# Attention half reordered: value products in pairs, first maximum scores spread over the period, three probability buffers

## What was changed

`prob` has three buffers in place of two (columns 0 and 1 share one). On TensorE column 3's value products move into the next period, ahead of column 0's; columns 1 and 2 stand together near the period's end. The scores for the next group's maxima move: those of column 0 from behind the exponent scores of column 2 to behind those of column 1, ahead of G0 and O; those of column 1 to behind O. K0 moves up, G0 and G1 back. ScalarE and VectorE are reordered to suit, the layernorm statistics now behind the first maximum. SyncE's loop is unchanged.

```diff
-RING = ("XT", "G0", "V0", "Q0", "MT23", "K0", "O", "Q1", "K1", "V1", "G1", "MT01")
+RING = ("XT", "V0", "Q0", "K0", "MT23", "G0", "O", "Q1", "K1", "V1", "MT01", "G1")
...
-        prob = sb("prob", [P, 2, HEADS, P])
+        prob = attention.enter_context(nc.sbuf_tensor("prob", [P, 3, HEADS, P], F32))
+        PROB = (0, 0, 1, 2)
...
     VectorE, iteration:
-                if span.follows:
-                    denominators(*before, COLS - 1)
                 if span.next2:
                     input_lo(high("XT"), u)
                 column_max(it, u, COLS - 1)
                 if span.follows:
-                    gate_values(*before, COLS - 1)
+                    gate_values(*before, 2)
                 if span.next2:
                     project_qk("Q0", u, high("Q0"))
+                if span.follows:
+                    denominators(*before, 3)
+                if span.next2:
+                    project_qk("K0", u, high("K0"))
                 denominators(it, u, 0)
+                if span.follows:
+                    gate_values(*before, 3)
+                if span.next1:
+                    column_max(it, u + 1, 0)
                 if span.next3:
                     layernorm_stats(*third)
...
-                if span.next2:
-                    project_qk("K0", u, high("K0"))
                 if span.follows:
                     residual(*before, count("O"))
                 gate_values(it, u, 0)
-                denominators(it, u, 1)
                 if span.next2:
                     project_qk("Q1", u, high("Q1"))
                 if span.next1:
-                    column_max(it, u + 1, 0)
+                    column_max(it, u + 1, 1)
                 if span.next2:
                     project_qk("K1", u, high("K1"))
-                gate_values(it, u, 1)
-                if span.next1:
-                    column_max(it, u + 1, 1)
-                denominators(it, u, 2)
                 if span.next1:
                     column_max(it, u + 1, 2)
+                denominators(it, u, 1)
+                denominators(it, u, 2)
...
-                gate_values(it, u, 2)
+                gate_values(it, u, 1)
     TensorE, iteration:
                 scores_for_max(u, COLS - 1)
-                feature("G0")
+                value("V0")
                 attend_scores(0)
-                value("V0")
...
                 feature("Q0")
+                feature("K0")
+                if span.follows:
+                    attend_last_values()          # column 3 of the group before
                 if span.next1:
                     attend_values(0)
...
                 attend_scores(1)
-                feature("K0")
+                next_scores(0)
+                feature("G0")
                 if span.follows:
                     pe.wait_ge(gated_ready, after(*before, COLS, COLS))
                     bank_free(it, u, "O")
                     output_item(1 - u, ring[:, PAR["O"], :])
-                attend_values(1)
+                next_scores(1)
                 feature("Q1")
 
                 attend_scores(2)
-                next_scores(0)
                 feature("K1")
+                value("V1")
...
-                attend_values(2)
-                next_scores(1)
 
                 attend_scores(3)
-                value("V1")
-                feature("G1")
                 next_scores(2)
                 if span.next1:
...
                     transpose_maxima("MT01", 0)
+                attend_values(1)
+                attend_values(2)
+                feature("G1")
...
-                attend_values(3)
+                    attend_values(3)
```

More of the change, by code:

```diff
@@ L32 @@
 SCALE = float(HD) ** -0.5
-RING = ("XT", "G0", "V0", "Q0", "MT23", "K0", "O", "Q1", "K1", "V1", "G1", "MT01")
+RING = ("XT", "V0", "Q0", "K0", "MT23", "G0", "O", "Q1", "K1", "V1", "MT01", "G1")
 PAR = {item: k % 2 for k, item in enumerate(RING)}
-ACT_READS = ("XT", "G0", "V0", "Q0", "MT23", "K0", "Q1", "K1", "V1", "G1", "MT01")
+ACT_READS = ("XT", "V0", "Q0", "K0", "MT23", "G0", "Q1", "K1", "V1", "MT01", "G1")
 DVE_READS = ("XT", "Q0", "K0", "O", "Q1", "K1")
-PROLOGUE = ("XT'", "Q0'", "K1'", "K0'", "V0", "Q1'", "XT", "G0", "K1", "V1", "G1", "Q0", "K0", "Q1", "MT01")
+PROLOGUE = ("XT'", "Q1'", "Q0'", "K0'", "K1'", "V0", "XT", "G0", "K1", "V1", "Q0", "G1", "K0", "Q1", "MT01")
 class Span:
@@ L286, in _ @@
                 sp.dma_start(stack[3 * HD:STACK_ROWS, u, 1, :, :], minus_ones[:, :]).then_inc(minus_in, 16)
-            sp.wait_ge(ring_dve, dve_read.prologue("Q1'"))
+            sp.wait_ge(ring_dve, dve_read.prologue("K1'"))
             build_stacks(0, 0, STACK_DMAS)
@@ L548, in exponentials @@
                 act.wait_ge(sexp_ready, after(it, u, COLS, c + 1))
-                if not (first and c < 2):
-                    act.wait_ge(pv_ready, after(it, u, COLS, c - 1))
-                nc.scalar.activation(prob[:, c % 2], score_exp, ACT.Exp, scale=SCALE).then_inc(prob_ready, 1)
+                if c == 1 or c == 0 and not first:
+                    act.wait_ge(pv_ready, after(it, u, COLS, (-2, 1)[c]))
+                nc.scalar.activation(prob[:, PROB[c]], score_exp, ACT.Exp, scale=SCALE).then_inc(prob_ready, 1)
             def gates(it, u, c):
@@ L573, in iteration @@
                 if span.follows:
-                    gates(*before, COLS - 1)
+                    gates(*before, 2)
+                if span.next1:
+                    project_v("V0", 1 - u, count("V0"))
+                exponentials(it, u, 0, span.first)
+                if span.next2:
+                    project_qk("Q0", u, count("Q0"))
+                if span.next2:
+                    project_qk("K0", u, count("K0"))
+                if span.follows:
+                    gates(*before, 3)
+                maxima("MT23", 1, count("MT23"))
+                exponentials(it, u, 1, span.first)
                 if span.next1:
                     project_gate("G0", 1 - u, count("G0"))
-                exponentials(it, u, 0, span.first)
-                if span.next1:
-                    project_v("V0", 1 - u, count("V0"))
-                if span.next2:
[L581 to L585, removed]
                 if not span.next1:
@@ L593, in iteration @@
                     project_qk("K1", u, count("K1"))
-                gates(it, u, 1)
+                if span.next1:
+                    project_v("V1", 1 - u, count("V1"))
                 exponentials(it, u, 3, span.first)
                 if span.next1:
-                    project_v("V1", 1 - u, count("V1"))
+                    maxima("MT01", 0, count("MT01"))
+                gates(it, u, 1)
+                if span.next1:
                     project_gate("G1", 1 - u, count("G1"))
-                    maxima("MT01", 0, count("MT01"))
-                gates(it, u, 2)
             input_hi(filled.prologue("XT'"), 0)
-            for item in ("Q0'", "K1'", "K0'"):
+            for item in ("Q1'", "Q0'", "K0'", "K1'"):
                 project_qk(item[:2], 0, filled.prologue(item))
             project_v("V0", 0, filled.prologue("V0"))
-            project_qk("Q1", 0, filled.prologue("Q1'"))
             input_hi(filled.prologue("XT"), 1)
@@ L611, in _ @@
             project_v("V1", 0, filled.prologue("V1"))
+            project_qk("Q0", 1, filled.prologue("Q0"))
             project_gate("G1", 0, filled.prologue("G1"))
-            for item in ("Q0", "K0", "Q1"):
+            for item in ("K0", "Q1"):
                 project_qk(item, 1, filled.prologue(item))
@@ L622, in _ @@
                 iteration(g // 2, g % 2)
-            gates(LOOPS - 1, 1, COLS - 1)
+            gates(LOOPS - 1, 1, 2)
+            gates(LOOPS - 1, 1, 3)
             def margin_tanh(it, u):
@@ L911, in iteration @@
                 if span.next1:
-                    column_max(it, u + 1, 0)
+                    column_max(it, u + 1, 1)
                 if span.next2:
                     project_qk("K1", u, high("K1"))
-                gate_values(it, u, 1)
-                if span.next1:
-                    column_max(it, u + 1, 1)
-                denominators(it, u, 2)
                 if span.next1:
                     column_max(it, u + 1, 2)
-                else:
+                denominators(it, u, 1)
+                denominators(it, u, 2)
+                if not span.next1:
                     dve.wait_ge(logit_ready, 1)
@@ L936, in _ @@
             layernorm_stats(0, 1)
-            for item in ("Q0'", "K1'", "K0'", "Q1'"):
+            for item in ("Q1'", "Q0'", "K0'", "K1'"):
                 project_qk(item[:2], 0, act_read.prologue(item))
@@ L955, in _ @@
             choose_two(0, 0)
-            denominators(LOOPS - 1, 1, COLS - 1)
-            gate_values(LOOPS - 1, 1, COLS - 1)
+            gate_values(LOOPS - 1, 1, 2)
+            denominators(LOOPS - 1, 1, 3)
+            gate_values(LOOPS - 1, 1, 3)
             route_weights(0, 0)
@@ L1096, in values @@
```

(27 more changed lines are left out.)

## The computation

```python
x = x + attention(_ln_c(x), ...)        # x: 1 x 128 x 128 x 128 fp32 (s, i, c)
t = x as 16384 tokens of 128;  t = t + moe(_ln_t(t), ...)   # 8 experts, top 2

def attention(msa):                     # for each column i: attention over s, 8 heads of 32
    x = layernorm(msa) * gamma + beta
    Q, K, V = x @ Wq, x @ Wk, x @ Wv;  G = sigmoid(x @ Wg + bg)
    attn = softmax(einsum('bsihd,btihd->bihst', Q, K) / sqrt(32))
    return (G * einsum('bihst,btihd->bsihd', attn, V)) @ Wo + bo
```

## The kernel as it stood

| what | value |
|---|---|
| median of three runs | 1025.1 us |
| profiled execution, its span | 1025.31 us, 1023.5 us |
| TensorE, VectorE, ScalarE, GpSimd busy | 95%, 78%, 74%, 59% |
| TensorE busy, 100 to 500 us | 399.72 of 400 us, granted clock 1.00 |
| stack copies | 384 of 128 KB, median 2.4 us to landing |
| two first blocks of maximum scores, start | 301.64 us, 318.38 us |

### Its profile

How to read it: one execution, slowest core, us unless ns; L and a number is a source line. 1 busy time by engine, 2 the same in 40 slices (tenths; PEclk the granted TensorE clock), 3 DMA queues, 4 the chain that set the end, 5 groups by cost and what they waited for, 6 DMA issues and landing times.

```text
span 1023.5 us, 27940 instructions
## 1 busy us (share of the span) xinstructions
PE 977.2 (95%) x8961; PEld 762.8 (75%) x8961; DVE 794.2 (78%) x2194; ACT 753.9 (74%) x1379; POOL 600.9 (59%) x530
## 2 busy tenths in 40 slices
PE   3799999999999999999998799999999999999998
PEld 2577777777777777777776577777787777778776
DVE  5487877778778777787876688888888888888885
ACT  2476777777877777777776577778777777877776
POOL 5343443435252534344332388898888889888885
PEclk9799999999999999999999999999999999999999
DMA  3644444443535353544442256555555655555663
GB/s 88 153 101 119 103 113 114 103 123 93 133 97 128 94 124 93 123 101 115 112 97 64 89 183 192 168 176 181 175 175 191 190 170 174 184 172 174 192 193 118
DMA packets 69330, 140.53 MB, mean 137 GB/s; under 512 B 12275, under 2 KB 19123, under 8 KB 69299
## 3 DMA queue, kind: packets, MB, share of 16 engines
q1 hardware_dynamic: 68592, 139.94, 49.3%
q10 hardware_dynamic: 704, 0.20, 0.1%
HBM read 79.52 MB, written 9.96 MB: 87 GB/s over the span
## 4 chain that ended last, share of the span: by engine, by line
PE 48%; issue 20%; POOL 19%; SPq 5%; DMA 3%; ACT 2%; DVE 2%; POOLq 1%; DVEq 0%
POOL scaled_lo L473 9%; PE bank L1047 7%; PE bank L1096 6%; PE bank L1087 5%; PE bank L1079 5%; PE bank L1048 5%; PE bank L1049 5%; PE bank L1113 5%; SPq L272 5%; PE bank L1099 5%; POOL gate_exp L466 3%; POOL xn L455 3%; POOL xn L460 3%; PE bank L1309 2%; PE bank L1053 2%
## 5 line engine op out<-in xcount | busy, mean ns | idle before, releaser
L473 POOL TENSOR_TENSOR scaled_lo<-scaled_h,scaled_hi 128x512 fp32r<-128x512 f32 x192 | 245.4, 1292 | 78.9 <-ACT scaled_hi L639 78.5
L651 ACT ACTIVATE bank<-bank,b_col 128x512 f32<-128x512 f32 x256 | 168.6, 659 | 73.7 <-PE bank L1049 70.5
L408 POOL TENSOR_TENSOR rstd<-var_eps,pow_half 128x4 f32<-128x4 f32 x32 | 32.6, 1018 | 292.5 <-DVE var_eps L718 292.5
L1047 PE MATMUL bank<-t_hi,w_hi 128*128 128x512 f32 x448 | 194.0, 433 | 4.3 <-DVE t_lo L731 2.9
L1049 PE MATMUL bank<-t_hi,w_lo 128*128 128x512 f32 x448 | 178.4, 398 | 0.0
L1048 PE MATMUL bank<-t_lo,w_hi 128*128 128x512 f32 x448 | 177.9, 397 | 0.0
L743 DVE TENSOR_REDUCE row_max<-bank 128x8 bf16<-128x1024 f32 x128 | 155.8, 1217 | 25.1 <-PE bank L1079 25.0
L993 DVE TENSOR_TENSOR scaled_h<-bank,spread 128x512 f32<-128x512 f32 x192 | 132.1, 688 | 46.2 <-ACT bank L651 36.0
L551 ACT ACTIVATE prob<-bank 128x1024 f32<-128x1024 f32 x128 | 130.9, 1023 | 35.0 <-PE bank L1087 34.8
L737 DVE TENSOR_TENSOR qk_parts<-bank,qk_parts 128x512 bf16<-128x512 f32 x128 | 88.2, 689 | 78.1 <-ACT qk_parts L528 78.0
L528 ACT ACTIVATE qk_parts<-bank 128x512 bf16<-128x512 f32 x128 | 76.5, 598 | 84.5 <-PE bank L1049 81.0
(11 more groups left out here) (117 smaller groups left out, 2103.4 us busy)
## 6 DMA issues: line engine op xcount, KB each, us to landing
spread<-comb_rows SPq DMA_DIRECT2D x128, 512.0 KB, 5.9
stack<-qk_parts SPq DMA_DIRECT2D x384, 128.0 KB, 2.4
xres<-in_x_dram SPq DMA_DIRECT2D x32, 256.0 KB, 2.9
out_dram<-result SPq DMA_DIRECT2D x32, 256.0 KB, 7.3
comb_t<-comb_rows SPq DMA_DIRECT2D x64, 32.0 KB, 2.7
stack<-max_t SPq DMA_DIRECT2D x64, 4.0 KB
comb_rows<-comb_parts SPq DMA_DIRECT2D x32, 32.0 KB, 1.5
w_raw<-in_L_ffn_w_dram SPq DMA_DIRECT2D x1, 512.0 KB
```

The costliest lines, as they stand in the source:

```text
L473: nc.gpsimd.tensor_tensor(scaled_lo[:, e % RING_H, :], scaled_h[:, e % RING_H, :], scaled_hi[:, e % RING_H, :].bitcast(F32), ALU.subtract) ...
L651: nc.scalar.activation(hidden(e), hidden(e), ACT.Gelu, bias=b1_col[:, e:e + 1]).then_inc(act_ready, 1)
L1047: nc.tensor.matmul(dst, lhs_hi, rhs_hi, start=True, stop=False)
```

## Expected

The loop from first maximum scores through K1 and stack copies was taken to bound the kernel: 2.8 + 4.2 + 0.3 + 10.5 = 17.8 us, about 1.1 us lost in some 30 periods, giving 1058 us, range 1043 to 1071.

## On the chip

New time over old: 1.1004, so slower.

The changed kernel takes 1128.2 us (median of four runs, 1127.03 to 1130.08) against 1025.3 us (four runs): ratio 1.1004, 95% interval 1.0985 to 1.1023. The profiled execution has a span of 1127.3 us. It is 103 us slower, three times the loss forecast.

The account below looks back on a forecast made before the run.

Parts of the forecast that it names:

- the loss forecast: Attention half: about 1.1 us lost in each of some 30 periods, as first maximum scores wait for the stack's DMAs.
- That the loop would bind, and where the wait would stand: K1, stack copies, first maximum scores: loop longer than TensorE's work; these scores wait about 1.1 us per period for the copies.
- 4.2 us of work: TensorE, between first maximum scores and K1: G0, output product, second maximum scores, Q1, column 2's exponent scores add 4.2 us.
- The loop's length at full clock: From first maximum scores through K1 and stack copies to the next scores: 2.8 + 4.2 + 0.3 + 10.5 = 17.8 us.
- The stretch from scores to K1's read: From first maximum scores to VectorE's reading of K1: 2.8 us before, plus 4.2 of TensorE work and 0.3 for VectorE.
- 0.3 us for a maximum: VectorE: a maximum of 1.2 us, now between Q1 and K1, adds about 0.3 us to the loop.
- the sum: Loop through K1, stack copies and first maximum scores: 2.8 + 4.2 + 0.3 + 10.5 = 17.8 us.
- The stretch from K1's read to the reader: SyncE's queue and DMA, from K1's read to the stack's landing: 10.5 us of issue and transfer.
- the whole 1.25 us wait for the maxima: SyncE's queue: the 1.25 us wait within the 11.8 us from K1's read to the landing was taken as removed.
- TensorE's speed behind the wait: TensorE's work between scores and K1 was priced at old lengths: output product 1.95 us, a projection about 0.7.
- The gain from pairing: Paired value products on TensorE save a few tenths of a us per period, but inside a wait.

## Review

### Why the direction was right and the size wrong

**The main cause.** The change moves the scores for the next group's first maximum, which read a stack built from K1 of the period before, ahead of the output product, Q1 and more, while K1 stays behind them. K1, SyncE's twelve copies and these scores then form a loop through three engines and the DMA queue that is longer than TensorE's work. TensorE waits 1.8 us per period for the copies, and after most of these waits its clock falls to the lower level, which adds 1.6 us inside the same loop (20.05 us against 18.49 with the wait filled by spare projections). The period goes from 16.66 to 20.05 us, thirty times. With the first two blocks of scores put back behind the output product and all the rest of the change kept, the kernel took 1030.2 us, and the wait was gone.

**That the loop would bind, and where the wait would stand: right.** The argument was that the old order left 2.2 us between the stack's landing and its reader, and that 4.2 us of work was being put between reader and K1. The wait appeared at the first maximum scores, for the stack's copies. Moving the first of these blocks ahead of the output product in the kernel before, with its maximum and nothing else of the change, cost 136.6 us (1026.03 to 1162.65); a second wait that this move makes, 0.89 us of Q1 for VectorE's reading of K0, is in it.

**The loop's length at full clock: 17.8 us forecast, 18.49 us measured** (with the wait filled by spare projections). The stretch from scores to K1's read came near, 7.3 against 7.45 us, in part by luck. It holds 0.3 us for a maximum that VectorE "now" has between Q1 and K1, and one stood there in the kernel before as well, right ahead of K1's reading at 303.74 us. In the kernel before, TensorE's first instruction of Q1, then VectorE's maximum:

```profile
300.38 0.50 PE L1047 MATMUL bank<-t_hi,w_hi 128*128 128x512 f32 x1
```

```profile
302.61 1.21 DVE L743 TENSOR_REDUCE row_max<-bank 128x8 bf16<-128x1024 f32 x1
```

From Q1's first instruction on TensorE (300.38 us) to the end of K1's reading (304.42) it took 4.04 us before, and 4.03 us in the changed kernel with the wait filled (317.61 to 321.64). What grew is the way from the scores to Q1: they began 1.26 us behind Q1 before and 3.42 us ahead of it there, 4.7 us in all, where the sum had 4.2 + 0.3. The stretch from K1's read to the reader was 11.04 us, not 10.5. The prediction ended it where the DMA engines' bytes stopped, and it took out the whole 1.25 us wait for the maxima. In the kernel after, the stack's bytes stop by about 309.0 us and the scores begin at 309.44, 0.4 us later; and 0.11 us still lies between the end of the two early copies and the issue of the maxima. The Trainium skill, "DMA: Bandwidth & Descriptors", section "Anatomy of one DMA — SWDGE (gpsimd) path", says of a DMA issued by GpSimd that its semaphore can only fire when the last byte is confirmed to have landed; the copies here are issued by SyncE, and the 0.4 us agree with it in kind only. The whole error in the loop is 0.7 us x 30, some 20 us: with it the forecast of 1058 us would have been some 1079 us.

**The step that failed: TensorE's speed behind the wait.** The sum took the output product at 1.95 us and the projections at their old length, with TensorE idle for about 1.1 us in each period ahead of them, and put the clock's share at nothing without a reason. Measured, the granted clock was 0.63 over the 4.61 us behind a wait of 1.8 us, and the output product took 2.7 to 3.6 us in most periods. With projections filling the wait, the product was back at 1.95 us, and the kernel fell from 1128.2 to 1090.7 us, work added and all. So the term left out is worth at least 37 us. It counts in full because the slow stretch lies inside the loop that binds: a slower product delays K1, the copies, and the next scores by as much. The trace after shows the same without any experiment. Between 130 and 590 us every fourth or fifth period kept its clock (product 1.95 us at 173.21, 272.05, 370.90, 449.62 and 548.43 us), and from its first maximum scores to the next it took 18.46 to 18.49 us, the loop at full clock; the others took 20.0 to 20.2. The Trainium skill, "TensorE: Matmul & The Clock Gate", section "HAM oscillation — how this bites in real kernels", tells of a kernel that waits for a DMA in each tile and starts each tile cold, and prices the penalty as the throttled time times one half. A granted clock of 0.63 means 0.74 of the 4.61 us on the lower of the two levels, so by that an estimate is 0.74 x 4.61 x 0.5 = 1.7 us; the trace agrees with this price, with 1.6 us.

**The gain from pairing: none to be seen.** The forecast gave it a few tenths per period, hidden in the wait. With the wait removed and the pairs kept, a period took 16.67 us, against 16.66 before. The value products' weight loads did wait less for their probabilities (4.2 us in 100 to 500 us, against 13.4), but the maximum scores waited longer for a maximum (13.1 against 10.1 us) and TensorE was busy for 397.13 of 400 us, against 399.72. So a gain of that size may have been used up; no run isolates it.

**Adding up.** Forecast 1.1 us per period; measured 3.39 = 1.8 for the loop at full clock (18.49 - 16.66) + 1.6 for the clock, less the few periods that kept theirs, plus longer ones at the start and the end (up to 21.5 us). Over thirty periods that is 101.8 of 103 us.

**What stays open.** There is no time for a kernel whose loop is changed through SyncE's list, as by an input load behind the copies; that the issues of 0.64 us per copy are the largest part (twelve take 7.6 of 18.49 us) rests on the traces. Whether the queue or the DMA engines set the 0.64 us is not shown either: the 4 KB copy of the maxima holds the queue for 0.71 us, which speaks for the queue, but the engines are busy for 88% of the time while the ten copies go out (305 to 307 us). Why some waits lower the clock and others don't stays open.

### What to carry to other kernels

Before an item moves forward in a software pipeline, add up the loop through what produces its operand: the engine work from consumer to producer, every engine that reads in between, the queue's issues in order, and the landing up to the reader's start. If it exceeds the engine's work per period, the item waits in each period, whatever else the reordering saves. And price a recurring wait on TensorE with the work right behind it at the lower clock as well; if that work lies in the same loop, the loop grows by it.

### What had not been expected of the hardware

- Work added to TensorE made the kernel faster: two spare projections in the wait, about 1.4 us per period, took it from 1128.2 to 1090.7 us.
- The wait's length alone doesn't say whether the clock falls. In the changed kernel a wait of 1.80 us was followed by a granted clock of 0.63, one of 1.70 us (to 448.40 us) by 1.00, and one of 1.81 us (to 547.23 us) by an output product at its full speed of 1.95 us; in the kernel before with the first maximum scores ahead of the output product, a wait of 2.33 us was followed by 1.00.
- Ten stack copies on SyncE's queue took 6.38 us to issue in the kernels before and after alike, 0.64 us each. A stack of twelve, with the load and the maxima, holds the queue for 9.2 us from K1's read on, and this, not the 1.8 us from the last issue to the reader, is most of the latency.
